# Flamingo gated cross-attention block: one head to each 32-row tile of the score matmuls, and the keys' inverse roots for two context tiles together

**Profile.** The page is one execution under the profiler, slowest core; times in us unless marked ns, Lnnn a source line. Parts: engine busy times, 40 slices in busy tenths (PEclk is TensorE's granted clock), DMA queues, the critical chain, the costliest instruction groups (busy, mean ns, idle before and its releaser), DMA issues.

```text
span 1484.2 us, 65540 instructions
## 1 busy us (share of the span) xinstructions
PE 1424.1 (96%) x26474; PEld 1016.1 (68%) x26474; DVE 1075.4 (72%) x2878; ACT 1226.1 (83%) x2971; POOL 761.8 (51%) x2594
## 2 busy tenths in 40 slices
PE   4689999999999999999999999999999999988997
PEld 3457777777777777777777777777777777764664
DVE  6857777777777777777777777777777777756996
ACT  2759898998899998989989898998998898983553
POOL 1045555555555655555555555555565555531221
PEclk9979999999999999999999999999999999998999
DMA  5023444434434444444343433434434344330000
GB/s 121 5 57 82 83 85 84 82 83 83 82 84 81 84 82 83 83 83 84 81 84 82 84 84 83 84 84 84 82 85 82 83 84 83 84 49 1 17 17 19
DMA packets 265415, 109.26 MB, mean 74 GB/s; under 512 B 211723, under 2 KB 265115, under 8 KB 265118
## 3 DMA queue, kind: packets, MB, share of 16 engines
q1 hardware_dynamic: 265118, 105.08, 36.0%
HBM read 52.86 MB, written 1.84 MB: 37 GB/s over the span
## 4 chain that ended last, share of the span: by engine, by line
PE 94%; DVE 2%; ACT 2%; DMA 1%; SPq 1%; issue 0%; DVEq 0%; ACTq 0%
PE Y L1002 37%; PE PV L1026 23%; PE S L1012 13%; PE XC L944 9%; PE Y L449 2%; PE XK L1041 2%; PE S L473 2%; PE PV L491 1%; PE XK L445 1%; PE S L480 1%; PE S L970 1%; DMA wn_kv<-in_L_xattn_Wv_dram 1%; ACT prob L708 1%; PE S L470 1%; PE XK L441 0%
## 5 line engine op out<-in xcount | busy, mean ns | idle before, releaser
L708 ACT ACTIVATE prob<-S 125x896 f32<-125x896 f32 x768 | 666.9, 934 | 3.7 <-PE S L1012 3.7
L830 DVE COPY kc<-Y 128x256 f32<-128x256 f32 x384 | 162.9, 424 | 305.4 <-ACT ksq L695 305.4
L1026 PE MATMUL PV<-prob,v 125*27 125x168 f32 (+1 forms) x9216 | 371.7, 294 | 0.3 <-ACT prob L708 0.3
L1026 PEld LDWEIGHTS PV<-prob,v 125*27 125x27 f32 (+1 forms) x9216 | 246.4, 103 | 61.7 <-issue 0.8
L1002 PE MATMUL Y<-w_hi,cth 128*128 128x512 f32 x768 | 273.2, 437 | 4.5 <-DVE kc L830 4.5
L605 POOL TENSOR_TENSOR kmh<-kme,c_half 128x32 f32<-128x32 f32 x384 | 98.6, 257 | 343.9 <-ACT kr L702 343.9
L1012 PEld LDWEIGHTS S<-q_bd,kt 32*128 32x128 f16 x12288 | 159.5, 93 | 145.9 <-issue 145.9
L1002 PE MATMUL Y<-w_hi,ctl 128*128 128x512 f32 x768 | 243.2, 397 | 0.0
L1002 PE MATMUL Y<-w_lo,cth 128*128 128x512 f32 x768 | 242.2, 396 | 0.0
L692 ACT COPY v<-Y 128x256 f32<-128x256 f32 x384 | 143.1, 373 | 103.7 <-PE Y L1002 103.7
L1012 PE MATMUL S<-q_bd,kt 32*128 32x112 f16 x12288 | 220.1, 209 | 5.1 <-ACT prob L708 5.1
(11 more groups left out here) (147 smaller groups left out, 1652.9 us busy)
## 6 DMA issues: line engine op xcount, KB each, us to landing
cx<-in_ctx_dram SPq DMA_DIRECT2D x384, 125.0 KB
kt<-kp SPq DMA_TRANSPOSE x384, 3.1
xs<-in_x_dram SPq DMA_DIRECT2D x4, 448.0 KB
out_dram<-xs SPq DMA_DIRECT2D x32, 56.0 KB
wn_qkv<-in_L_ffn_W_qkv_dram SPq DMA_DIRECT2D x1, 768.0 KB, 11.7
xs<-in_x_dram SPq DMA_DIRECT2D x4, 64.0 KB
wn_q<-in_L_xattn_Wq_dram SPq DMA_DIRECT2D x1, 256.0 KB, 7.2
wn_kv<-in_L_xattn_Wk_dram SPq DMA_DIRECT2D x1, 256.0 KB, 8.6
```

The lines of the kernel that those rows point to most:

```text
L708: nc.scalar.activation(dst, S[0:MT, 2 * half:2 * half + 2, 0:448], ACT.Exp, scale=DH ** -0.5).then_inc(done, 1)
L830: nc.vector.tensor_copy(kc[:, T % K_BUFS], Y[:, 0:256].rearrange("p (h d) -> p h d", d=DH)).then_inc(y_free, 1)
L1026: tail = nc.tensor.matmul(PV[32 * quad:32 * quad + heads * VW, at * N:(at + heads) * N], v9[0:MT, T % VB, h * VW:(h + heads) * VW], prob[0 ...
```

**Starting point.**

| what | value |
|---|---|
| time, median of 3 (lowest to highest) | 1485.82 us (1481.05 to 1490.33) |
| the profiled execution: its own time, its span | 1486.03 us, 1484.2 us |
| busy share: PE, ACT, DVE, POOL | 96%, 83%, 72%, 51% |
| granted TensorE clock, mean; in the loop over tiles | 0.986; 1.00 |
| chain that ended last: PE's share | 94% (Y 37%, PV 23%, S 13%, XC 9%) |
| one loop turn: starts of two successive score stages | 700.27 and 703.43 us |
| loop over tiles, about 92 to 1340 us | 1248 us for 384 tiles |
| idle time of DVE ahead of the copy kc, for ACT's ksq | 305.4 us in all |
| idle time of ACT ahead of the copy v, for PE's Y, from 300 to 1200 us | 70.6 us |
| the wait of the DMA queue for kp, from 300 to 1200 us | 382.2 us, 273 times |
| DMA share of 16 engines in the loop | 0.42 |
| landing of kt, from its issue | 2.4 / 3.1 / 5.0 us (least, median, most) |

**Computes.**

```python
def _L0_xattn_ref(x, context, Wq, Wk, Wv):     # x (32, 56, 256), context (32, 1500, 256)
    q = x @ Wq.T
    k_raw = context @ Wk.T
    v_raw = context @ Wv.T
    q = q.reshape(b, n, NHEADS, HEAD_DIM).transpose(0, 2, 1, 3)      # 32 heads of 8
    kv = jnp.concatenate([k_raw, v_raw], axis=-1)
    kv = kv.reshape(b, m, NHEADS, HEAD_DIM, 2)
    k = kv[..., 0].transpose(0, 2, 1, 3)
    v = kv[..., 1].transpose(0, 2, 1, 3)
    q = _rmsnorm(q)                            # t * rsqrt(mean(t * t) + 1e-6), per head
    k = _rmsnorm(k)
    scores = jnp.einsum('bhnd,bhmd->bhnm', q, k) * HEAD_DIM ** (-0.5)
    attn = jax.nn.softmax(scores, axis=-1)
    out = jnp.einsum('bhnm,bhmd->bhnd', attn, v)
    return out.transpose(0, 2, 1, 3).reshape(b, n, NHEADS * HEAD_DIM)

x = x + jnp.tanh(g_xattn[0]) * _L0_xattn_ref(_layernorm(x), ctx_2048, Wq, Wk, Wv)
x = x + jnp.tanh(g_ffn[0]) * _L0_ffn_ref(_layernorm(x), W_gate, W_qkv)     # a small gated attention
```

**Change tried.** The 32-row tile of kt now holds one head four times over: high, low, high, low of its 8 dimensions, where it held high and low of two heads. The transposed queries are stored as high, high, low, low of one head, so that one matmul of 32 rows sums all four products, with 56 columns, straight from q_t. The score of a context tile is still 32 weight loads and 32 matmuls, but each matmul has half the columns and stands alone (start and stop both set). kp and kt are twice as wide (1024 instead of 512 f16 in each row), VectorE writes both copies by reading khat through a broadcast, and q_bd with its masks and its GpSimd multiplications is gone. GpSimd's and ScalarE's steps of the inverse roots take two tiles at once, on 64 columns. The projection and the transposition of the context run one tile further ahead, and v9 and kc have one buffer more.

```diff
-KT_BUFS, KP_BUFS, K_BUFS, C_BUFS = 5, 3, 3, 3
+KT_BUFS, KP_BUFS, K_BUFS, C_BUFS, R_BUFS = 5, 3, 4, 3, 3
-AHEAD_P, AHEAD_N, AHEAD_T = 5, 3, 7
+AHEAD_P, AHEAD_N, AHEAD_T = 6, 3, 8
-VB = 8
+VB = 9
-        kp = sb("kp", [P, KP_BUFS, H // 2, 2, 2 * DH], F16)
-        kt = sb("kt", [P, KT_BUFS, KG, P], F16)
-        q_bd = sb("q_bd", [P, 2, CHUNKS_K, 2, N], F16)
+        kp = sb("kp", [P, KP_BUFS, H, 4, DH], F16)
+        kt = sb("kt", [P, KT_BUFS, CHUNKS_K, P], F16)
...
-                sp.dma_start_transpose(kt[:, T % KT_BUFS], kp[:, T % KP_BUFS].rearrange("p g a r -> p (g a r)")
+                sp.dma_start_transpose(kt[:, T % KT_BUFS], kp[:, T % KP_BUFS].rearrange("p h a d -> p (h a d)")
...
-            def build_q(n, c):
-
-                src = q_t[:, c, n // 2:n // 2 + 1, HALF * (n % 2):HALF * (n % 2) + N]
-                nc.gpsimd.tensor_tensor(q_bd[:, n % 2, c], src.broadcast_to((P, 2, N)), mask_q[:], ALU.mult
-                                        ).then_inc(qbd_ready, 1)
...
-                pool.wait_ge(ms_done, T + 1)
-                nc.gpsimd.tensor_tensor(kme[:, T % K_BUFS], kms[:, T % K_BUFS], c_eps[:], ALU.add).then_inc(me_done, 1)
+                pool.wait_ge(ms_done, 2 * u + 2)
+                nc.gpsimd.tensor_tensor(kme[:, u % R_BUFS], kms[:, u % R_BUFS], c_eps[:], ALU.add).then_inc(me_done, 1)
...
-            for T in range(-AHEAD_P, NT - AHEAD_P):
-                keys_eps(T + AHEAD_P)
-                if T >= 0 and 2 <= T % TILES < 2 + CHUNKS_K and T // TILES + 1 < B:
-                    build_q(T // TILES + 1, T % TILES - 2)
-                keys_rsqrt(T + AHEAD_P)
+            for u in range(NT // 2):
+                keys_eps(u)
+                keys_rsqrt(u)
...
-                if is_rows(T + AHEAD_P):
-                    keys_estimate(T + AHEAD_P)
+                if is_rows(T + AHEAD_P) and (T + AHEAD_P) % 2:
+                    keys_estimate((T + AHEAD_P) // 2)
...
-            hat = khat[:].rearrange("p (g h) d -> p g (h d)", h=2)
+            hat = khat[:].rearrange("p (h o) d -> p h o d", o=1).broadcast_to((P, H, 2, DH))
...
-                nc.vector.tensor_copy(kp[:, T % KP_BUFS, :, 0], hat).then_inc(hi_done, 1)
+                nc.vector.tensor_copy(kp[:, T % KP_BUFS].rearrange("p h (b a) d -> p h b a d", a=2)[:, :, :, 0], hat
+                                      ).then_inc(hi_done, 1)
...
-                parts = kp[:, T % KP_BUFS]
+                parts = kp[:, T % KP_BUFS].rearrange("p h (b a) d -> p h b a d", a=2)
                 dve.wait_ge(hi_done, T + 1)
-                nc.vector.tensor_tensor(parts[:, :, 1], hat, parts[:, :, 0], ALU.subtract).then_inc(lo_done, 1)
+                nc.vector.tensor_tensor(parts[:, :, :, 1], hat, parts[:, :, :, 0], ALU.subtract).then_inc(lo_done, 1)
...
-                for g in range(KG):
-                    for part in range(2):
-                        for i in range(4):
-                            rows = slice(32 * i, 32 * i + 32)
-                            tail = nc.tensor.matmul(S[:, i, g * 2 * N:(g + 1) * 2 * N], kt[rows, T % KT_BUFS, g],
-                                                    q_bd[rows, (T // TILES) % 2, part * KG + g]
-                                                    .rearrange("p h n -> p (h n)"),
-                                                    start=(part == 0), stop=(part == 1))
+                n = T // TILES
+                for c in range(CHUNKS_K):
+                    for i in range(4):
+                        rows = slice(32 * i, 32 * i + 32)
+                        tail = nc.tensor.matmul(S[:, i, c * N:(c + 1) * N], kt[rows, T % KT_BUFS, c],
+                                                q_t[rows, c, n // 2, HALF * (n % 2):HALF * (n % 2) + N],
+                                                start=True, stop=True)
                 tail.then_inc(sc_done, 1)
```

More of the change, by code:

```diff
@@ L29 @@
 CHUNKS_K = H // 4
-KG = H // 8
-KT_BUFS, KP_BUFS, K_BUFS, C_BUFS = 5, 3, 3, 3
+KT_BUFS, KP_BUFS, K_BUFS, C_BUFS, R_BUFS = 5, 3, 4, 3, 3
 CX_BUFS = 6
@@ L64, in gated_attention_kernel @@
         ident16 = sb("ident16", [P, P], F16)
-        mask2 = sb("mask2", [P, 2])
-        mask_q = sb("mask_q", [P, 2, N], F16)
         mask8 = sb("mask8", [P, 8])
@@ L97, in gated_attention_kernel @@
         q_r = sb("q_r", [P, CT * H])
-        q4 = sb("q4", [P, 2, 2, CT * H // 2, 2, 2 * DH], F16)
+        q4 = sb("q4", [P, 2, CT * H, 4, DH], F16)
         cx = sb("cx", [P, CX_BUFS, D])
@@ L105, in gated_attention_kernel @@
         ksq = sb("ksq", [P, 2, H, DH])
[L106 to L117, removed]
+        kms = sb("kms", [P, R_BUFS, 2, H])
+        kme = sb("kme", [P, R_BUFS, 2, H])
+        kln = sb("kln", [P, R_BUFS, 2, H])
+        kr0 = sb("kr0", [P, R_BUFS, 2, H])
+        kmh = sb("kmh", [P, 2, H])
+        kn1 = sb("kn1", [P, 2, H])
+        c_eps = sb("c_eps", [P, 2, H])
+        c_half = sb("c_half", [P, 2, H])
+        c_three = sb("c_three", [P, 2, H])
+        kn2 = sb("kn2", [P, 2, H])
+        kn3 = sb("kn3", [P, 2, H])
+        kr = sb("kr", [P, R_BUFS, 2, H])
         kc = sb("kc", [P, K_BUFS, H, DH])
         khat = sb("khat", [P, H, DH])
-        kp = sb("kp", [P, KP_BUFS, H // 2, 2, 2 * DH], F16)
-        kt = sb("kt", [P, KT_BUFS, KG, P], F16)
-        q_bd = sb("q_bd", [P, 2, CHUNKS_K, 2, N], F16)
+        kp = sb("kp", [P, KP_BUFS, H, 4, DH], F16)
+        kt = sb("kt", [P, KT_BUFS, CHUNKS_K, P], F16)
         prob = sb("prob", [P, 2, H * N])
@@ L175, in gated_attention_kernel @@
         y_free = sem("y_free")
-        sc_done, expa_done, expb_done, qbd_ready = map(sem, ("sc_done", "expa_done", "expb_done", "qbd_ready"))
+        sc_done, expa_done, expb_done = map(sem, ("sc_done", "expa_done", "expb_done"))
         pv_done, pvs_ready, sel_done, den_done, x1_done = map(sem, (
@@ L587, in _, with keys_eps, keys_rsqrt @@
             tail.then_inc(s_fill, 1)
-            def build_q(n, c):
-                src = q_t[:, c, n // 2:n // 2 + 1, HALF * (n % 2):HALF * (n % 2) + N]
-                nc.gpsimd.tensor_tensor(q_bd[:, n % 2, c], src.broadcast_to((P, 2, N)), mask_q[:], ALU.mult
-                                        ).then_inc(qbd_ready, 1)
-            def keys_eps(T):
-                pool.wait_ge(ms_done, T + 1)
-                nc.gpsimd.tensor_tensor(kme[:, T % K_BUFS], kms[:, T % K_BUFS], c_eps[:], ALU.add).then_inc(me_done, 1)
[L600 to L604, removed]
+            def keys_eps(u):
+                pool.wait_ge(ms_done, 2 * u + 2)
+                nc.gpsimd.tensor_tensor(kme[:, u % R_BUFS], kms[:, u % R_BUFS], c_eps[:], ALU.add).then_inc(me_done, 1)
+            def keys_rsqrt(u):
+                k = u % R_BUFS
+                pool.wait_ge(me_done, u + 1)
+                pool.wait_ge(r0_done, u + 1)
                 nc.gpsimd.tensor_tensor(kmh[:], kme[:, k], c_half[:], ALU.mult)
                 nc.gpsimd.tensor_tensor(kn1[:], kr0[:, k], kr0[:, k], ALU.mult).then_inc(newton, 1)
-                pool.wait_ge(newton, T * 4 + 1)
+                pool.wait_ge(newton, u * 4 + 1)
                 nc.gpsimd.tensor_tensor(kn2[:], kn1[:], kmh[:], ALU.mult).then_inc(newton, 1)
-                pool.wait_ge(newton, T * 4 + 2)
+                pool.wait_ge(newton, u * 4 + 2)
                 nc.gpsimd.tensor_tensor(kn3[:], kn2[:], c_three[:], ALU.add).then_inc(newton, 1)
-                pool.wait_ge(newton, T * 4 + 3)
+                pool.wait_ge(newton, u * 4 + 3)
                 nc.gpsimd.tensor_tensor(kr[:, k], kn3[:], kr0[:, k], ALU.mult).then_inc(newton, 1)
@@ L615, in _ @@
             pool.wait_ge(s_const, 1)
-            pool.wait_ge(q_done, 1)
-            for c in range(CHUNKS_K):
-                build_q(0, c)
-            for T in range(-AHEAD_P, NT - AHEAD_P):
-                keys_eps(T + AHEAD_P)
-                if T >= 0 and 2 <= T % TILES < 2 + CHUNKS_K and T // TILES + 1 < B:
-                    build_q(T // TILES + 1, T % TILES - 2)
-                keys_rsqrt(T + AHEAD_P)
+            for u in range(NT // 2):
+                keys_eps(u)
+                keys_rsqrt(u)
             ffn_gpsimd(pool)
@@ L639, in _ @@
             for i in range(4):
-                to = wq_t[:].rearrange("p c (g i f) -> p c g i f", g=KG, i=4)[:, :, :, i]
-                of = S[:, 3].rearrange("p (c i g f) -> p c i g f", c=IC, i=4, g=KG)[:, :, i]
+                to = wq_t[:].rearrange("p c (g i f) -> p c g i f", g=CHUNKS_K, i=4)[:, :, :, i]
+                of = S[:, 3].rearrange("p (c i g f) -> p c i g f", c=IC, i=4, g=CHUNKS_K)[:, :, i]
                 tail = nc.scalar.copy(to, of)
@@ L695, in drain_projection, with keys_estimate @@
                 nc.scalar.activation(ksq[:, T % 2], y_keys, ACT.Square, scale=DH ** -0.5).then_inc(sq_done, 1)
-            def keys_estimate(T):
-                k = T % K_BUFS
-                act.wait_ge(me_done, T + 1)
+            def keys_estimate(u):
+                k = u % R_BUFS
+                act.wait_ge(me_done, u + 1)
```

(37 more changed lines are left out.)

**Effect.** Run time went down by 4.1%.

| | before | after |
|---|---|---|
| time, median (lowest to highest) | 1484.45 us (1481.05 to 1490.33) | 1425.04 us (1419.98 to 1427.52) |
| ratio after to before, 95% interval | | 0.9591 (0.9549 to 0.9634): faster, by 59 us |
| span of the profiled execution | 1484.2 us | 1418.2 us |
| one loop turn, median between starts of score stages | 3.17 us | 2.98 us |
| first to last start of a score stage | 97.33 to 1335.37 us | 95.74 to 1273.18 us |

The page of the changed kernel: the engines' busy times, the queue that carries loads and transposes (packets, MB, share of 16 engines), the engines of the chain that ended last, and the groups of VectorE (busy time, mean ns of one, idle time ahead of them).

The account below looks back on a forecast made before the run. The prediction took TensorE's chain, 3.16 us a turn, to bound the loop: 54 us saved in its score stage, cut to 40 us in all because the DMA queue keeps some, gave 1445 us, range 1412 to 1520.

Parts of the forecast that it names:

- The chain: Loop over tiles: waits run through TensorE alone, 3.16 us a turn; only shortening its stages or another engine exceeding a turn counts.
- The score stage: TensorE's eight rounds of four matmuls, 0.51 us: halving 112 columns saves at most 0.20 us a turn, 0.14 us expected.
- The discount of 0.06 us a turn: TensorE's score matmuls: 32 weight loads stay, loads and issue keep part, so 0.14 us saved instead of 0.20 us.
- VectorE: Cast from 0.29 to some 0.43 us, subtraction from 0.48 to 0.69 us: 0.35 us more against 0.79 us idle a tile.
- with little left: VectorE's added work fits its idle time, with little to spare in the four turns of a batch with closing steps.
- The transpose: DMA queue: issue doubles from 1.19 to 2.4 us, about 2.9 us with the load, mean 3.0 or 3.1 us.
- the slower outcome: Transpose more than doubles in issue or landing: turn 3.3 us, scores wait for kt, 1535 us; slower by over 1%: 0.20.
- 54 us of TensorE: Score stage in the loop: 0.14 us saved a turn, 384 times, gives 54 us.
- 14 us for the queue: DMA queue bounds near TensorE's new turn and keeps some of the 54 us gain, leaving 40 us in all.

**Why the prediction was right, and where it was wrong.**

**Main cause.** The kernel is 59 us faster (0.9591, 0.9549 to 0.9634) because each of the 32 score matmuls of a context tile streams 56 columns instead of 112. TensorE sets the loop's turn in both kernels, and its score stage shrank from 0.51 to 0.32 us and the turn from 3.17 to 2.98 us. With the 112 columns put back alone the kernel took 1490.17 us, as slow as before. With the paired roots and the longer look-ahead alone, on the old score layout, it took 1489.60 us.

**The chain.** The prediction said that in the loop only TensorE's own stages count, as long as no other engine needs more than a turn. That was right: in an ordinary turn the chain of waits runs through the four TensorE stages in both kernels, and over the whole run TensorE has 94% of the chain before and 89% after. The paired roots gave only idle time (ScalarE's wait ahead of the copy v from 70.6 to 111.2 us, from 300 to 1200 us, where they were put in alone). With them ScalarE's busy time fell from 1226.1 to 1174.7 us, 0.13 us a tile where the prediction had about 0.2; off the path that changes nothing.

**The score stage: right in kind, wrong in size.** From the projection's 0.46 ns a column the prediction took 0.20 us a turn as the most that half the columns can save, and then lowered it to 0.14 us, because the 32 weight loads stay and loads and issue would keep part. Measured: 0.19 us. There is such a floor, but it lies lower: with only 28 columns in each matmul the stage still took 0.30 us, 0.02 less than with 56. The weight loads of the kernel before spanned 0.41 us, yet that was not their own speed: they stood behind the matmuls of 112 columns. They span 0.27 us once those are short, and 0.41 us again in the changed kernel with the 112 columns put back. The discount of 0.06 us a turn, 23 us in all, was too large by 0.05 us, 18 us.

**VectorE: right in size, but it was not free in every turn.** The cast and the subtraction were expected at 0.43 and 0.69 us, by the queries' cast of 1024 elements and subtraction of 512, and measured 431 and 693 ns. They fit into idle time, "with little left" in the closing turns of a batch. There it did cost time, in every second batch. The timeline of VectorE and of TensorE in two such turns of the changed kernel:

```profile
702.50 0.69 DVE L836 TENSOR_TENSOR kp<-khat,kp 128x512 f16<-128x512 f32 x1
703.11 0.42 DVE L804 TENSOR_TENSOR ctl<-XC,cth 128x256 fp32r<-128x256 f32 x1
703.56 0.42 DVE L854 TENSOR_TENSOR xs<-xs,att 56x256 f32<-56x256 f32 x1
704.01 0.42 DVE L809 COPY kc<-Y 128x256 f32<-128x256 f32 x1
```
```profile
704.09 0.44 PE L924 MATMUL XC<-ident,cx 128*128 128x128 f32 x2
704.59 0.71 PE L981 MATMUL Y<-w_hi,cth 128*128 128x512 f32 x2
```

VectorE has no gap in such a turn; its copy kc, which empties the single buffer Y, ends at 704.43 us, and the next projection starts at 704.59 instead of straight behind the transposition. The two turns take 3.17 and 3.28 us, and the fifteen such pairs cost 15 x (0.19 + 0.30) = 7 us. In the batches between, VectorE runs the same instructions in these turns with smaller steps, 0.34 us from the start of kc to the next start where it is 0.46 here, and TensorE keeps its 2.98 us. The slow batches are those whose 56 rows lie on partitions 64 to 119; the others have theirs on 0 to 55. The kernel before shows the same 0.46 and 0.34 us in its closing turns, so the change did not bring the longer steps; it took away the idle time that hid them. Why these rows go with longer steps stays open.

TensorE is close to this limit in every turn. The timeline of an ordinary turn, first of the kernel before and then of the changed one, shows kc and the projection that follows it:

```profile
704.16 0.42 DVE L830 COPY kc<-Y 128x256 f32<-128x256 f32 x1 [0.86 <-ACT ksq L695]
704.96 0.71 PE L1002 MATMUL Y<-w_hi,cth 128*128 128x512 f32 x2
```
```profile
669.76 0.42 DVE L809 COPY kc<-Y 128x256 f32<-128x256 f32 x1 [0.37 <-ACT ksq L680]
670.37 0.71 PE L981 MATMUL Y<-w_hi,cth 128*128 128x512 f32 x2
```

From the end of kc to the next projection there are 0.37 us before and 0.19 us after (medians), and 0.15 us in the closing turns, where kc is what the projection waits for. By these numbers, an estimate, another 0.04 us off TensorE's stages would make the readers of Y the limit of the turn.

**The transpose: wrong.** The prediction took the issue of the doubled DMA transpose to double, from 1.19 to about 2.4 us, so that the DMA queue would come to 2.9 us a turn, 3.0 to 3.1 in the mean, and keep 14 us of the gain. The issue takes 1.23 us at twice the width (median; the mean went from 1.26 to 1.44), and with the load's 0.52 us (mean) the queue issues for 1.96 us a turn. It stayed off the path, waiting for kp 293.8 us from 300 to 1200 us. Nor did the slower outcome come that the prediction priced at 1535 us, an issue or a landing more than twice as long. What doubled is the packets behind the issue: the DMA engines' share from 300 to 1200 us went from 0.42 to 0.81, the median landing from 3.1 to 3.6 us, and that fits into the 5.8 us (median) from the issue to the scores. The reserve shrank: the median landing came 3.8 us ahead of its scores before and 2.3 us after. Only some late ones (the longest landing is 6.7 us) hold the scores: TensorE's matmuls waited for kt in four turns from 300 to 1200 us, 2.1 us in all, and the long turns outside a batch's closing add up to about 3 us in the whole loop.

**The sum.** 383 turns, each shorter by 0.187 us (3.167 to 2.980), are 72 us; long turns take back 10 us, 7 of them the closing turns. From the first to the last score stage the trace shows 1238.0 us before and 1177.4 after, 61 us less, beside 59 us in the medians. The forecast of 1445 us came from 54 us of TensorE less 14 us for the queue: the first was too small by 18 us and the second was not there, against 10 us of long turns that the sum did not count. So the forecast lies within 20 us of the measured time in part by luck: two terms made the gain too small by 32 us, and the long turns that were left out hid 10 of them.

**What to carry to other kernels.**

Price a matmul stage by its columns and by its count of load and matmul pairs separately: halving the columns paid nearly in full here (0.19 of 0.20 us) down to the pairs' floor, and a span of weight loads that stand behind long matmuls says nothing of that floor. Work that is added to engines with idle time costs nothing until some turns have extra steps; look at those turns, not at the mean. When the engine that sets the turn gets faster, look how near the next limit is, here the readers of a single buffer. A transpose's issue time on the queue is not to be scaled with its bytes without a row that shows it.

**What the runs showed of the hardware.**

Four matmuls on different 32-row tiles ran side by side, so the floor is one of rounds of four: the four of a round start 3 to 4 ns apart, then there is a step of 15 ns with 56 columns and of 38 ns with 112 (medians). With 56 columns the starts of the 32 matmuls of a stage lie within 0.204 us, 26 ns for a round of four; with 28 columns within 0.200 us, 26 ns a round; with 112 within 0.365 us, 47 ns a round, all at a granted clock of 1.00 from 300 to 1200 us. The Trainium skill, in "TensorE: Matmul & The Clock Gate", section "Back-to-back issue gap", puts the gap at about 60 cycles, some 25 ns, for any 1 to 64 columns. The trace agrees with that number for a round of four row tiles, not for each matmul, of which four come in that time.

The issue of a DMA transpose within the core took 1.19 us for 512 f16 a row and 1.23 us for 1024 (medians).
